# Three places instead of four for the units' queries and keys in an attention kernel

**Profile.** One profiled execution on the slowest core, in us unless ns is written; L12 is line 12 of the kernel. 1 busy time (PEld: TensorE's weight loads), 2 busy tenths in 40 slices (PEclk: granted clock), 3 DMA queues, 4 the chain that ended last, 5 costly groups with the idle time before them and its releaser, 6 DMA issues. The chain is left out here.

```text
span 2908.0 us, 44313 instructions
## 1 busy us (share of the span) xinstructions
PE 2510.8 (86%) x16093; PEld 1219.3 (42%) x16095; DVE 1931.5 (66%) x2833; ACT 1617.5 (56%) x3264; POOL 1085.5 (37%) x1255
## 2 busy tenths in 40 slices
PE   5999994999999999999999998888787759776946
PEld 3555552344444444444444443333332325443335
DVE  5889885877777777787777778777674534333413
ACT  2555552466677677767677765555554535443721
POOL 3555544122223222332222232111247846674223
PEclk9999996799999999999999999898888879897978
DMA  5888887333444545445444443223325533553259
GB/s 154 226 244 236 233 219 199 74 95 87 140 120 131 154 119 152 114 120 154 122 138 131 125 138 93 82 74 83 66 63 78 81 70 82 115 108 69 49 175 321
DMA packets 424266, 380.69 MB, mean 131 GB/s; under 512 B 99664, under 2 KB 352752, under 8 KB 424048
## 3 DMA queue, kind: packets, MB, share of 16 engines
q1 hardware_dynamic: 371296, 354.50, 44.9%
q0 software_dynamic: 52752, 23.36, 4.2%
HBM read 218.64 MB, written 140.34 MB: 123 GB/s over the span
## 5 line engine op out<-in xcount | busy, mean ns | idle before, releaser
L1224 DVE TENSOR_REDUCE b_block_max<-b_sm 128x8 f32<-128x1024 f32 x1152 | 1353.2, 1218 | 686.6 <-PE b_sm L939 684.0
L1189 ACT ACTIVATE b_probs<-b_st 128x512 f32<-128x512 f32 x2304 | 1255.9, 605 | 724.1 <-PE b_st L962 700.1
L921 PE MATMUL b_sm<-b_ks,b_qs 96*128 96x512 bf16 (+3 forms) x3072 | 734.7, 340 | 132.4 <-DVE b_block_max L1224 106.4
L962 PE MATMUL b_st<-b_qs,b_ks 99*128 99x512 bf16 (+3 forms) x3072 | 785.6, 334 | 35.5 <-DMA b_qs<-b_mrows 28.7
L1436 POOL TENSOR_SCALAR_AFFINE_SELECT b_probs<-b_probs 128x1024 f32<-128x1024 f32 (+1 forms) x320 | 296.0, 929 | 1086.3 <-ACT b_probs L1189 1085.8
L979 PE MATMUL b_acc<-b_probs,b_vv 128*32 128x512 f32 (+3 forms) x6144 | 594.7, 522 | 22.5 <-POOL b_probs L1436 22.3
L921 PEld LDWEIGHTS b_sm<-b_ks,b_qs 96*128 96x128 bf16 x3072 | 282.5, 100 | 489.0 <-DVE b_block_max L1224 199.0
L962 PEld LDWEIGHTS b_st<-b_qs,b_ks 99*128 99x128 bf16 x3072 | 277.9, 99 | 380.7 <-issue 189.7
L939 PE MATMUL b_sm<-b_mask,b_neg_ident 128*128 128x256 bf16 (+1 forms) x1280 | 334.3, 261 | 0.0
L979 PEld LDWEIGHTS b_acc<-b_probs,b_vv 128*32 128x32 f32 x6144 | 175.0, 115 | 296.7 <-issue 218.4
L939 PEld LDWEIGHTS b_sm<-b_mask,b_neg_ident 128*128 128x128 bf16 x1280 | 128.5, 100 | 58.2 <-issue 8.8
(11 more groups left out here) (168 smaller groups left out, 2095.2 us busy)
## 6 DMA issues: line engine op xcount, KB each, us to landing
b_qs<-qk_scratch SPq DMA_DIRECT2D x384, 128.0 KB
b_ks<-qk_scratch SPq DMA_DIRECT2D x384, 128.0 KB
v_scratch<-a_vst SPq DMA_DIRECT2D x128, 256.0 KB, 3.7
b_vv<-v_scratch SPq DMA_DIRECT2D x64, 512.0 KB, 4.5
qk_scratch<-a_main_parts SPq DMA_DIRECT2D x128, 192.0 KB, 3.1
qk_scratch<-a_turned_parts SPq DMA_DIRECT2D x128, 192.0 KB, 3.4
b_pair_y<-b_yo SPq DMA_DIRECT2D x256, 64.0 KB
b_pair_den<-den_scratch SPq DMA_DIRECT2D x256, 64.0 KB
```

Source lines behind the costliest of these rows:

```text
L921: return nc.tensor.matmul(out[:, col:col + n], qs[r][0:SROWS, h, t * P:(t + 1) * P], ks[r][0:SROWS, h, first:first + n], start=start, stop ...
L962: last = nc.tensor.matmul(st[:, uses % BANKS, col:col + w], ks[r][0:MASK_TERM, h, j * P:(j + 1) * P], qs[r][0:MASK_TERM, h, 512 * (half + ...
L1189: nc.scalar.activation(probs[n % PBUFS][:, h, :], st[:, uses % BANKS, :], ACT.Exp).then_inc(st_read, 1)
L1224: nc.vector.tensor_reduce(to, of, AX.X, ALU.max).then_inc(sm_read, 1)
```

**Starting point.**

- three runs, us: 2894.31, 2901.46, 2902.93 (median 2901.46)
- profiled execution, us: 2909.78, span 2908.0, mean granted clock 0.93
- busy: TensorE, VectorE, ScalarE, GpSimd: 86%, 66%, 56%, 37%
- loads of queries and keys (line 794): 384 + 384 issues of 128 KB
- `v_scratch` stores, 256 KB; value loads, 512 KB: 3.7 us and 4.5 us from issue to landing (median)
- TensorE's waits for loads of queries and keys: one, 22.4 us, at the start of `attend`

**Task.**

```python
xn = _layernorm(x, axis=-1)
s = _L0_attn_ref(xn, Wq, Wk, Wv, Wo, bo)              # rotary, causal softmax attention, projection
g = _silu(_L0_ffn_ref(xn, g1, w_qkv, w_o, g2, w_router, w1, w2))
                                                      # y = xn + mha(rmsnorm(xn)); y + moe(rmsnorm(y)), top 2 of 8
x = x + s * g
```

**Change tried.** The constant that gives the number of places goes from 4 to 3.

```diff
-RING = 4
+RING = 3
```

**Forecast.** The prediction took TensorE's in-order queue in the attention stage to bound the kernel. Waits of 516 us, 90 us in slower units and 60 us for the clock, less 25 us, gave +640 us: 3540 us, between 3320 and 3740 us.

**Effect.** Change in run time: +22.2%.

With three places the kernel takes 3541.99 us (median of four runs, 3537.95 to 3543.61) against 2898.33 us before (median of four, 2894.31 to 2902.93): 1.222 times as long, 95% interval 1.219 to 1.224, or 643.7 us more. The profiled execution took 3540.43 us, its span is 3538.7 us and its mean granted clock 0.857 where it was 0.93.

The account below looks back on a forecast made before the run.

Parts of the forecast that it names:

- The step that TensorE sets the pace: Attention stage: TensorE, busy 480 of 500 us, sets the pace; its in-order queue stops at whatever its next matmul awaits.
- The size of one wait: Ahead of the first maxima of unit u+2: about 14 us in odd units, 10 us in even, 12 us on average.
- The term, 43 units of 12 us or 516 us: Attention units at full pace: about 43 units each wait 12 us for late loads, 516 us in all.
- The step that failed in kind is the clock's: Matmuls behind the new waits: TensorE idles more than a quarter there, so slow matmuls add 60 us.
- The slower units: 18 attention units with longer steps and idle time to absorb the wait: 5 us each, 90 us.
- What was to come back from earlier row transfers and a shorter first load: Row transfers and the first load at the start: earlier and shorter, they give back about 25 us.
- The strongest other way: Loads in attention: twelve transfers land within 5 us, leaving only the shorter start, about 2890 us; within 0.3%: 0.02, faster: 0.02.

**Why the prediction came out in the sum, and which of its terms did not.**

The main cause is shown: TensorE waits for queries and keys that are issued too late, 61 new waits of together 732 us (754.8 less 22.4 at the start). TensorE's other idle time shrank in return by about a quarter of that, and its matmuls were busy 76 us longer at a lower clock. With four places kept and only the load made as late, the kernel took 3556 us, so the place count itself costs nothing that these runs show. With three places and the loads put ahead of the moves in SyncE's queue it took 3124 us; with three places and the maxima begun one step later, 3316 us.

- The step that TensorE sets the pace and that its in-order queue stops at the first maxima of the unit after next: as forecast. It is busy 1195 of 1252 us at full pace before, and stands at that place for each of the 61 units loaded in the loop after.
- The size of one wait, put at 14 us in odd and 10 us in even units: 12.9 and 9.3 us in two units of the trace after, 11.1 us on average over the full-pace units. The term, 43 units of 12 us or 516 us, was too large and missed by most, 60 us: it measured 456.1 us, and 24 us of the difference are the two units by which 41 fall short of 43. The last load issue read from the trace before had taken 1.98 us, a slow one; the median is 0.6 us.
- The step that failed in kind is the clock's, 60 us in all, reasoned from the share of time in which TensorE is idle. TensorE's busy time rose by 88.6 us in the full-pace units, and it hardly followed the idle time: in the runs that cut the waits there from 456 to 285 and 157 us it still rose by 84.9 and 73.1 us. In these runs it is a price for each wait more than for its length. In the slower units, whose granted clock was 0.87 before already, it fell by 9.0 us. A run that filled the waits with needless matmuls brought the clock at full pace from 0.85 to 0.98 and took 75.6 us of the busy time back, though only 29 us of the kernel's time.
- The slower units, 18 of 5 us or 90 us: the single waits were 13.8 us (276.5 us in 20), but 139 us of other idle time went in return, so 128.5 us in 21 units were left, with the clock in it. The mechanism, absorption, holds; the term was too small by some 40 us.
- What was to come back from earlier row transfers and a shorter first load, 25 us: about 36 us at full pace and 6.5 us at the start and the end. Of the 36 us, 19.5 us were waits for the row transfers, which no longer queue behind loads: in an odd unit before they were issued 1.8 us behind the last load, in an odd unit after about 13 us behind it. The first load's wait itself stayed at 22 us.

So the forecast of 3540 us met 3542 us by terms that were off by up to 60 us and made up for each other; that it came within 2 us is luck. The strongest other way, loads that land within the 5 us between the start of the move and the first maxima, did not come: twelve issues alone take 7.6 us.

The Trainium skill has the clock's part in "TensorE: Matmul & The Clock Gate", section "HAM oscillation — how this bites in real kernels": a wait for a transfer in every round lets the clock fall, and each round then starts cold. The trace agrees: 0.57 behind the wait, 1.00 further on. In "DMA: Bandwidth & Descriptors", section "Issuing engines are not separate DMA queues", it says that the time a sequencer needs to start a transfer is usually small beside the transfer. Here that holds for a single load, about 0.64 us against a median of 2.7 us from issue to landing, but not for twelve in one queue: their issues take 7.6 us, and the landing is the smaller part. Issuing from a second engine was not tried.

**What to carry to other kernels.**

A ring's size also fixes when the next load may be issued; before shrinking it, set the time from the freeing of a place to the last landing, with everything that stands before it in the issuing queue, against the time to the first use. In an in-order queue the first use is where a look-ahead begins, not where the unit's main work begins. If memory is needed, loads put ahead of the moves of results in the queue, or a shorter look-ahead, get back a large part: 418 and 226 of 643 us here. The two were not tried together, and no run shows what the shorter look-ahead costs with four places.

**What the runs showed of the hardware.**

- A wait of 3 to 5 us costs nearly the same clock as one of 9 to 13 us. At full pace TensorE was busy 1195.3 us before. That rose by 88.6 us with 456 us of waits in the kernel after, by 84.9 us with 285 us of waits where the maxima began a step later, and by 73.1 us with 157 us of waits where the loads came first. The same 41 units in these last two runs (length; busy time of TensorE, its weight loads, VectorE, ScalarE and GpSimd; granted clock, DMA share, GB/s):

```profile
550.00:2138.80 1588.80, 1280.20 (x8991) 595.46 (x8990) 930.60 (x1178) 882.21 (x1793) 349.81 (x582) 0.89 0.34 98
551.80:1997.60 1445.80, 1268.37 (x8991) 573.38 (x8990) 927.28 (x1177) 870.74 (x1794) 351.26 (x582) 0.93 0.37 108
```

The group of 32 matmuls with the values, 2.36 us long before, took 3.97 us behind a wait of 5.05 us (loads first) and 3.80 us behind one of 12.93 us (kernel after). The clock behind the wait of 5.05 us, and further on:

```profile
1560.10:1565.60 5.50, 5.46 (x37) 1.80 (x38) 1.23 (x1) 0.60 (x1) 0.00 (x0) 0.56 0.47 109
1565.60:1570.00 4.40, 4.40 (x28) 2.49 (x25) 2.80 (x3) 3.93 (x10) 3.07 (x6) 1.00 0.83 246
```

- An issue from SyncE takes much of its time whatever it carries: in the trace after the medians are 0.44 us for a row of 4 KB, 0.52 us for 64 KB and 0.60 us for 128 KB. The transfer engines were busy 0.61 of the time in the wait. A load that stands behind others in this queue therefore pays for their number more than for their bytes.
